# Order of work in a fused linear-attention and feed-forward layer: half-piece evacuations, Gram behind the feed-forward product, a second map spread over four slots

**Profiler page.** How to read it: one execution, slowest core, us unless ns; L and a number is a source line. 1 busy time by engine, 2 the same in 40 slices (tenths; PEclk the granted TensorE clock), 3 DMA queues, 4 the chain that set the end, 5 groups by cost and what they waited for, 6 DMA issues and landing times.

```text
span 545.8 us, 9413 instructions; the slowest of 8 cores (541.5 to 545.8 us)
## 1 busy us (share of the span) xinstructions
PE 403.7 (74%) x2624; PEld 190.3 (35%) x2624; DVE 268.7 (49%) x307; ACT 318.9 (58%) x462; POOL 312.4 (57%) x524
## 2 busy tenths in 40 slices
PE   0345797777748777888697799666987988978751
PEld 0344454433323333433243344322432433433320
DVE  2444567656766653544656555352644454343121
ACT  1666578854635353677567587834757665555541
POOL 4677675652422456656777766623676666665643
PEclk9999999998979997999898999967998998989977
DMA  8999984425453366847564745641474584774331
GB/s 213 217 257 251 262 251 154 154 61 162 121 108 86 92 195 140 221 147 193 136 212 102 211 117 176 142 130 19 104 248 119 154 216 154 152 239 116 114 99 77
DMA packets 80419, 86.24 MB, mean 158 GB/s; under 512 B 55280, under 2 KB 63472, under 8 KB 80368
## 3 DMA queue, kind: packets, MB, share of 16 engines
q1 hardware_dynamic: 73104, 63.85, 42.7%
q10 hardware_dynamic: 4608, 16.78, 9.2%
q0 software_dynamic: 2656, 5.01, 6.3%
HBM read 60.88 MB, written 16.91 MB: 143 GB/s over the span
## 4 chain that ended last, share of the span: by engine, by line
issue 23%; PE 21%; DVE 16%; ACT 13%; POOL 13%; DMA 11%; ACTq 1%; POOLq 1%; DVEq 1%; SPq 0%
PE PS_H L456 11%; DMA first<-x 6%; DVE big_aq L745 6%; POOL r_s L349 6%; PE PS_A L456 5%; POOL ve_s L347 4%; DMA wk_b<-wk 3%; ACT junk_b L895 3%; DVE kf_b L686 2%; PE PS_G L456 2%; PE PS_K L456 2%; ACT junk_b L886 2%; ACT junk_b L904 2%; ACT exq_b L845 2%; DMA rdbc_b<-rden_scratch 2%
## 5 line engine op out<-in xcount | busy, mean ns | idle before, releaser
L456 PE MATMUL PS_H<-big_wt,xn2t_b 128*128 128x512 bf16 x512 | 124.8, 399 | 18.2 <-ACT big_aq L878 10.4
L349 POOL TENSOR_TENSOR r_s<-ve_s,pw_s 128x1 f32<-128x1 f32 x128 | 75.3, 589 | 19.0 <-POOL ve_s L347 0.2
L745 DVE SCALAR_TENSOR_TENSOR big_aq<-PS_A,r_s,xb_b 128x1024 f32<-128x1024 f32 x24 | 30.8, 1284 | 110.6 <-POOL r_s L349 110.6
L347 POOL TENSOR_SCALAR ve_s<-ss_s 128x1 f32<-128x1 f32 x96 | 34.4, 358 | 84.9 <-ACT junk_b L904 54.3
L456 PEld LDWEIGHTS PS_H<-big_wt,xn2t_b 128*128 128x128 bf16 x512 | 50.8, 102 | 89.3 <-issue 39.3
L456 PE MATMUL PS_A<-big_a,qf_b 128*128 128x512 bf16 x256 | 62.2, 399 | 13.1 <-DVE big_aq L745 13.1
L904 ACT ACTIVATE junk_b<-big_aq,nm_s 128x1024 bf16<-128x1024 f32 x32 | 36.7, 1147 | 56.2 <-DVE big_aq L745 56.2
L347 POOL TENSOR_SCALAR ve_s<-ag_s 128x1 f32<-128x1 f32 x32 | 25.8, 808 | 72.0 <-DVE ag_s L679 71.5
L886 ACT ACTIVATE junk_b<-big_aq,nm_s 128x1024 bf16<-128x1024 f32 x32 | 36.8, 1149 | 38.6 <-POOL nm_s L380 38.6
L694 DVE SCALAR_TENSOR_TENSOR qf_b<-exq_b,qf_b 128x1024 bf16<-128x1024 bf16 x32 | 45.1, 1409 | 21.4 <-ACT exq_b L845 21.3
L834 ACT ACTIVATE kf_b<-PS_K 128x1024 bf16<-128x1024 f32 x32 | 32.6, 1020 | 35.2 <-PE PS_K L456 35.2
(11 more groups left out here) (92 smaller groups left out, 665.0 us busy)
## 6 DMA issues: line engine op xcount, KB each, us to landing
first<-x ACTq DMA_DIRECT2D x32, 512.0 KB, 5.7
xb_b<-x SPq DMA_DIRECT2D x32, 512.0 KB, 3.9
y<-big_aq SPq DMA_DIRECT2D x32, 512.0 KB, 2.9
rdbc_b<-rden_scratch SPq DMA_DIRECT2D x16, 512.0 KB, 7.5
xb_b<-wt SPq DMA_DIRECT2D x8, 512.0 KB, 10.8
xb_b<-wo SPq DMA_DIRECT2D x8, 512.0 KB, 7.8
big_a<-a POOLq DMA_DIRECT2D x1, 2048.0 KB, 40.1
big_aq<-a POOLq DMA_DIRECT2D x1, 2048.0 KB, 72.6
```

What stands on the lines that cost most here:

```text
L347: small(e.tensor_scalar(ve, var, scale, float(EPS_LN), ALU.mult, ALU.add))
L349: return e.tensor_tensor(dst, ve, pw_s[:], ALU.pow)
L456: return e.matmul(out, lhsT, rhs, start=start, stop=stop, skip_group_check=True)
L745: e.scalar_tensor_tensor(x1_b[g % 5], ps_att(g)[:], r2_s[g % 2][:], xb_b[xb_index(g) % 3][:], ALU.mult, ALU.add).then_inc(v_x1, 1)
```

**Timings so far.**

| what | value |
|---|---|
| profiled execution | 547.61 us, span of the slowest core 545.8 us |
| spans of the cores | 541.5 to 545.8 us |
| TensorE busy | 403.7 us (74%) |
| VectorE busy | 268.7 us (49%) |
| ScalarE busy | 318.9 us (58%) |
| GpSimd busy | 312.4 us (57%) |
| chain that ended last | issue 23%, TensorE 21%, VectorE 16%, ScalarE 13%, GpSimd 13%, DMA 11% |

**Task.**

```python
x = x + LN(attn(LN(x)))          # LN: no gain, eps 1e-5
x = x + LN(ffn(LN(x)))
def attn(x):                     # 16 heads of 64, no softmax
    q, k, v = x_h @ Wq_h, x_h @ Wk_h, x_h @ Wv_h
    qf, kf = elu(q) + 1, elu(k) + 1
    kv, z = kf.T @ v, kf.sum(0)              # over the 2048 rows of a sequence
    return concat_h((qf @ kv) / (qf @ z + 1e-6)) @ Wo
def ffn(x):                      # weights 1024 x 1024
    return tanh(x @ W @ A1 @ A2 + bias)
```

**Modification.**

- The copies of W @ A1 pieces and of their product with A2 are made in halves of 512 columns, with a semaphore step for each half; VectorE's list has the first half ahead of kf, the second behind it, and qf behind both.
- TensorE's list has k_feat ahead of gram in slots below 24, and ffn ahead of gram above; ffn is split in halves, and from tile 22 on odd tiles use PS_K.
- The last four key tiles of the second sequence go to s = 6 to 9, four query steps in pairs to s = 4 and 5, the Gram copy and its transpose to s = 11, kv_t to s = 12, and the eight map pieces to s = 12 to 15.
- scale_q is split in halves over two slots; for the first block it moves from slot 19 to slots 21 and 22.
- On GpSimd, from s = 0 on, norm1 comes behind rstd4, rstd2 and shift4.
- The identity and Wk are loaded as float32 on the SyncE queue ahead of the staged weights and cast by VectorE, in place of casting loads by GpSimd; the staging buffers move on by one.

```diff
 def k_tile(T):
     if 0 <= T < B0 + 4:
         return T
-    return T - 4 if B0 + 8 <= T < B0 + 12 else None
+    return T - 2 if B0 + 6 <= T < B0 + 10 else None
 def q_at(T):
...
-    return T - 16 if 28 <= T < 48 else None
+    if s in (4, 5):
+        return [2 * s + 4, 2 * s + 5]
+    return [s + 8] if 8 <= s < 24 else []
...
+def scale_at(T):
+    s = T - B0
+    if T in (21, 22):
+        return 0, T - 21
+    return (s // 4 + 1, s % 4 - 2) if 0 <= s < 28 and s % 4 >= 2 else None
+def kv_at(T):
+    s = T - B0
+    if T < B0:
+        return 0, [2 * (T - 19), None, 2 * (T - 19) + 1] if 19 <= T < 23 else [None] * 3
+    return 1, {12: [None, None, 0], 13: [1, None, 2], 14: [3, None, 4], 15: [5, 6, 7]
+               }.get(s, [None] * 3)
...
+    def ps_ffn(g):
+        return PS_K if g >= NG - 10 and g % 2 else PS_H
 # GpSimd, per slot
-                if k_tile(T + 1) is not None:
+                if T < B0 and k_tile(T + 1) is not None:
                     norm1(k_tile(T + 1))
...
                     shift4(s - 3)
+                if T >= B0 and k_tile(T + 1) is not None:
+                    norm1(k_tile(T + 1))
 # TensorE
             def q_half(i, h):
...
-                        e.wait_ge(v_q, i)
+                if i:
+                    e.wait_ge(v_q, 2 * i - 1 + h)
...
+                if T < NT:
+                    t1(T)
+                if b_tile(T) is not None:
+                    attend(s)
+                if FIRST_Q <= T < FIRST_Q + NCH:
+                    q_half(T - FIRST_Q, 0)
+                if FIRST_P <= T < FIRST_P + NCH:
+                    p_half(T - FIRST_P, 0)
+                if T == 18 or s == 12:
+                    kv_t(seq)
+                if kvs[0] is not None:
+                    kv_piece(seq, kvs[0])
+                if steps:
+                    q_step(steps[0])
+                if b is not None and T >= B0:
+                    den(b, s)
+                if FIRST_Q <= T < FIRST_Q + NCH:
+                    q_half(T - FIRST_Q, 1)
+                if FIRST_P <= T < FIRST_P + NCH:
+                    p_half(T - FIRST_P, 1)
+                if b_tile(T - 2) is not None:
+                    ffn_half(s - 2, 0, b)
+                if kvs[1] is not None:
+                    kv_piece(seq, kvs[1])
+                if b_tile(T - 2) is not None:
+                    ffn_half(s - 2, 1, b)
+                if kvs[2] is not None:
+                    kv_piece(seq, kvs[2])
                 if T < B0:
+                    if k_tile(T) is not None:
+                        k_feat(k_tile(T))
                     if last is not None:
                         gram(last)
                 else:
                     if last is not None:
                         gram(last)
+                    if k_tile(T) is not None:
+                        k_feat(k_tile(T))
 # VectorE, per slot, new order
+   gram_out; kf(T-1) from s = 0 on; stats1(T+1); recip; q_out/p_out(.., 0);
+   kf(T-1) below slot 24; kv_out(kvs[0]); resid; q_out/p_out(.., 1); qf; scale_q(half);
+   kv_out(kvs[1]); finish(s-3); kv_out(kvs[2]); second qf
```

More of the change, by code:

```diff
@@ L33, in k_tile @@
         return T
-    return T - 4 if B0 + 8 <= T < B0 + 12 else None
+    return T - 2 if B0 + 6 <= T < B0 + 10 else None
 def q_at(T):
+    s = T - B0
     if 11 <= T < 23:
-        return T - 11
-    return T - 16 if 28 <= T < 48 else None
+        return [T - 11]
+    if s in (4, 5):
+        return [2 * s + 4, 2 * s + 5]
+    return [s + 8] if 8 <= s < 24 else []
 def den_at(T):
@@ L48, in den_at @@
         return 0
-    if s == 13:
-        return 4
-    return s // 4 + 1 if s >= 0 and s % 4 == 0 and s <= 24 and s != 12 else None
+    return s // 4 + 1 if s % 4 == 0 and 0 <= s <= 24 else None
+def scale_at(T):
[4 more added lines that the diff above has]
+def kv_at(T):
+    s = T - B0
+    if T < B0:
+        return 0, [2 * (T - 19), None, 2 * (T - 19) + 1] if 19 <= T < 23 else [None] * 3
+    return 1, {12: [None, None, 0], 13: [1, None, 2], 14: [3, None, 4], 15: [5, 6, 7]
+               }.get(s, [None] * 3)
 def b_tile(T):
@@ L78, in build_nc @@
     wv_b = A("wv_b", [128, D], BF16)
+    eye_f = A("eye_f", [128, 128], F32)
     eye_b = A("eye_b", [128, 128], BF16)
@@ L105, in build_nc @@
     junk_b = A("junk_b", [128, D], BF16)
-    bias_b = xb_b[NSTAGE % 3]
+    bias_b = xb_b[(NSTAGE + 1) % 3]
     den_s = A("den_s", [16, 512], F32)
@@ L162, in build_nc @@
         s_out = [sem(f"out_stored{i}") for i in range(5)]
-        s_w = {n: sem(f"loaded_{n}") for n in ("eye", "wk", "wq", "wv", "a1", "a2")}
+        s_w = {n: sem(f"loaded_{n}") for n in ("eye", "wq", "wv", "a1", "a2")}
         s_ta = [sem(f"xn_transposed{i}") for i in range(2)]
@@ L178, in build_nc @@
         v_const = sem("dve_const")
+        v_w = sem("dve_eye_wk")
         v_bn = sem("dve_bn")
@@ L223, in xb_index @@
         def xb_index(g):
-            return NSTAGE + 1 + g
+            return NSTAGE + 2 + g
         def wait_xb(e, n):
@@ L234, in _, with load_first @@
         def _(e):
+            def load_first():
+                e.dma_start(out=eye_f[:], in_=eye_d).then_inc(s_w["eye"], 16)
+                e.dma_start(out=xb_b[0][:], in_=wk_d).then_inc(s_xb[0], 16)
             def stage(n):
@@ L237, in stage @@
                     e.wait_ge(g_w, n - 2)
-                src = wt_d if n < NCH else wo_d
-                e.dma_start(out=xb_b[n % 3][:], in_=src[rows(n % NCH), :]).then_inc(s_xb[n % 3], 16)
+                elif n == 2:
+                    e.wait_ge(v_w, 2)
+                src, i = wt_d if n < NCH else wo_d, n + 1
+                e.dma_start(out=xb_b[i % 3][:], in_=src[rows(n % NCH), :]).then_inc(s_xb[i % 3], 16)
             def load_bias():
@@ L243, in load_bias @@
                 e.dma_start(out=bias_b[:], in_=bias_d.broadcast_to([128, D])
-                            ).then_inc(s_xb[NSTAGE % 3], 16)
+                            ).then_inc(s_xb[(NSTAGE + 1) % 3], 16)
             def load_b(g):
@@ L248, in load_b @@
                 if g < 2:
-                    e.wait_ge(g_w, n - 2)
+                    e.wait_ge(g_w, NSTAGE - 1 + g)
                 elif g == 2:
-                    e.wait_ge(v_p, NCH)
+                    e.wait_ge(v_p, 2 * NCH)
                 else:
@@ L294, in store @@
                 e.dma_start(out=y_d[rows(g), :], in_=x1_b[g % 5]).then_inc(s_out[g % 5], 16)
+            load_first()
             for n in range(3):
@@ L369, in centre @@
                 settle()
-                wait_xb(e, n)
+                wait_xb(e, n + 1)
                 dst = big_wt if n < NCH else wo_b
-                e.tensor_scalar(chunk(dst, n % NCH, D), xb_b[n % 3][:], nw_s[j][:], 1.0,
+                e.tensor_scalar(chunk(dst, n % NCH, D), xb_b[(n + 1) % 3][:], nw_s[j][:], 1.0,
                                 ALU.add, ALU.mult).then_inc(g_w, 1)
@@ L424, in norm3 @@
                                 ALU.mult, ALU.add).then_inc(g_xn2, 1)
-            load("eye", eye_b[:], eye_d)
-            load("wk", wk_b[:], wk_d)
             e.memset(pw_s[:], -0.5).then_inc(g_const, 1)
@@ L473, in k_feat @@
                     e.wait_ge(s_ta[g % 2], 16 * (t // 2 + 1))
-                if g == 0:
-                    e.wait_ge(s_w["wk"], 16)
-                else:
+                if g:
                     e.wait_ge(*k_free[0])
@@ L523, in kv_piece @@
                 for h in range(2):
-                    if c:
+                    if n:
                         e.wait_ge((a_kv, v_kv)[h], n)
@@ L529, in q_half @@
             def q_half(i, h):
[L530 to L534, removed]
-                        e.wait_ge(v_q, i)
+                if i == 0 and h == 0:
+                    e.wait_ge(s_w["a1"], 16)
+                    e.wait_ge(g_w, NCH)
+                if i:
+                    e.wait_ge(v_q, 2 * i - 1 + h)
                 for k in range(NCH):
@@ L539, in q_half @@
                            chunk(big_wt, k, D)[:, h * 512:(h + 1) * 512], k == 0, k == NCH - 1)
-                if h:
-                    r.then_inc(p_qp, 1)
+                r.then_inc(p_qp, 1)
             def p_half(i, h):
[L544 to L549, removed]
+                if i == 0:
+                    e.wait_ge(s_w["a2"], 16)
+                    e.wait_ge(v_q, 2 * NCH)
+                else:
+                    e.wait_ge(v_p, 2 * i - 1 + h)
                 for k in range(NCH):
@@ L553, in p_half @@
                            chunk(a2_b, k, D)[:, h * 512:(h + 1) * 512], k == 0, k == NCH - 1)
-                if h:
-                    r.then_inc(p_pp, 1)
+                r.then_inc(p_pp, 1)
             def q_step(i):
@@ L601, in attend @@
                 r.then_inc(p_a, 1)
[L603 to L615, removed]
@@ L617, in _, with ffn_half @@
-            e.wait_ge(s_w["eye"], 16)
+            def ffn_half(g, h, b):
+                if h == 0:
+                    e.wait_ge(s_t2[g % 2], 16 * (g // 2 + 1))
+                    if g == 0:
```

(132 more changed lines are left out.)

**Predicted.** Three stretches were taken to bound the kernel where the change acts: q slots, p slots and the second map. 547.7 - 5 - 9 - 14 - 4 (Gram and r2 orders) = about 516 us, range 502 to 530.

**After the run.** Change in run time: -3.2%.

The changed kernel took 532.42 us (median of 4 runs, 528.60 to 545.05) against 547.59 us (547.46 to 547.73) for the kernel before. Ratios here compare only runs in which neither die of four cores ran slower than the other, and where a profiled run had such a die, its stretches are medians of the other die's cores. The ratio is 0.9676 (95% interval 0.9622 to 0.9731), or 529.9 us: 17.7 us faster, where 31.6 us were forecast (516 us, range 502 to 530).

The account below looks back on a forecast made before the run.

Parts of the forecast that it names:

- The q slots (W @ A1): Slots making q pieces, about 7.3 us each: half copies ahead of qf break the loop; some six slots gain, 5 us.
- The p slots (the product with A2): Scaling two slots later in halves, Gram behind k_feat and half copies remove most of TensorE's 6.58 us idling and more: 9 us.
- The second map: Two slots between residuals at 344.33 and 381.72, 18.5 us too long; spreading eight map pieces over four slots gives 14 us.
- The slots from 391 us on turn on residual, squares and GpSimd's small steps, which stay: Late slots, from 391 us: no gain there from the second PSUM tile for the feed-forward product.
- Gram behind the feed-forward product on TensorE, and GpSimd's rstd2 (r2) ahead of norm1: Both order changes together, in eight slots, were to give 4 us.
- the danger that the forecast named: norm1 behind r4, r2, shift4 delays transposes and features about 4 us in each of eight slots: 566 us; slower, chance 0.04.

**Why the direction was right and half the size was not.**

**Main cause.** The kernel became faster, by 17.7 us (ratio 0.9676), because the first 24 slots became 21.8 us shorter. With only those slots changed, and all of slots 24 on as in the old kernel, it took 526.5 us by its ratio (0.9614): as much gain as the full change gives. Within them the copies in halves of 512 columns, ahead of the query features (qf) in VectorE's list, are the largest part: with whole copies behind qf put back and all else as changed, the first residual came 13.7 us later and the kernel took 0.9822 of the old time.

**Inside the range, by luck.** 529.9 us lie 0.1 us below the upper end of 502 to 530, and the interval (526.9 to 532.9) reaches over it. Two errors partly cancelled: the first 24 slots gained 21.8 us where 5 + 9 were forecast, and the slots behind them, all taken together, gained nothing (by the stretches they lost 0.8 us) where 14 + 4 were forecast.

**The q slots (W @ A1), 5 us forecast: right.** The forecast said that the copy of a piece waits behind qf and TensorE for the copy. On core 2 of each trace the seven steps between copies fell from 47.0 to 41.5 us, mostly 6.07 us each, near the 6.4 that ScalarE's work was put at; with whole copies they were 47.9 again.

**The p slots (the product with A2), 9 us forecast: too small, and its cause open in part.** From the last q copy to the last p copy, on core 2, the old kernel took 75.1 us, the changed one 61.0. The forecast had VectorE stand at the scaling of the first block until its broadcast landed, and expected the delay by two slots to cure most of that. With the scaling put back early, alone, the first residual came 2.7 us later, which is within the scatter, where about 8 us had been expected. This does not make the wait harmless in the old kernel; it is gone because the broadcast leaves earlier now, 2.2 us after the reciprocal (132.26 to 134.41 us) in place of 8.1, so that VectorE waited for it only 0.23 us on core 4 even at the early place. The later place and the earlier broadcast each take the wait away, and no run undid both. The halves are not what brought the broadcast forward in the main: with whole copies put back it left 3.2 to 5.3 us after the reciprocal on the eight cores, and there too SyncE's transpose, which stood between the two in the old kernel, stands ahead of both. Which change of order moved it, no run shows. With whole copies the p slots took 66.3 us on core 2, so 5.3 of the 14.1 us hang on the halves; k_feat ahead of Gram was not tested alone. The changed loads can have given little: with whole copies the first q copy stood at 66.0 us, in the old kernel at 65.6 (medians of 8 cores).

One p slot became longer, which the forecast did not have. The reciprocal of the first block now stands ahead of the copies and of kf in VectorE's list, and VectorE waits there for the denominators, 4.4 to 6.3 us on the eight cores, where it did not wait before:

```profile
132.26 0.55 DVE L761 RECIPROCAL rden_r<-den_r 128x64 bf16<-128x64 f32 x1 [6.30 <-DMA den_r<-den_s]
```

The step between p copies around it took 12.65 us on this core, 7.32 before, while the step ahead of it fell from 12.04 to 7.36. No run moved the reciprocal.

**The second map, 14 us forecast: right in place and nearly in size.** The forecast put 18.5 us too much on the one slot that made all eight map pieces. From s = 15 to 16 the time fell from 28.2 to 15.2 us. With the scaling whole it fell to 13.1, and s = 11 to 15, where the pieces went, was then no longer than before (39.3 for 39.4), though the Gram copy had also left that stretch. By these figures the step from s = 15 to 16 alone is worth 15.1 us.

**"The slots from 391 us on turn on residual, squares and GpSimd's small steps, which stay": the step that failed.** From s = 16 to 31 the changed kernel took 144.0 us in place of 136.5. The forecast counted the scaling of query features in halves only where it helped and did not follow it into the later blocks. There the second half comes a slot later, in the last slot of the block, behind the residual and qf in VectorE's list; attend for the next block's first tile, which TensorE used to run a slot ahead of its residual, needs all four pieces. So TensorE waits (15.7 us in four waits, the first at s = 12), and after a wait of 5.15 us it runs the attend mostly at half the clock, 6.12 us for 3.62. The steps over the blocks' borders to s = 20 and 24 are 13.0 us in place of 9.2. With the scaling whole again at its old place the stretch was 136.6 us and the kernel took 0.9478 of the old time, about 519 us: the split alone costs 10.8 us, most of the 13.9 us by which the gain fell short.

**Gram behind the feed-forward product on TensorE, and GpSimd's rstd2 (r2) ahead of norm1, 4 us forecast: wrong.** From s = 0 to 3 the gain was 0.5 us, from s = 3 to 11 there was a loss of 6.3. Undoing the order of Gram changed nothing (94.2 us either way), though it moved 10 us of TensorE's waits from transposes to kf; a wait that goes away in one row and comes up in another was no limit. With norm1 put first again s = 0 to 3 was 3.3 us longer and s = 3 to 11 2.3 us shorter. So the danger that the forecast named, that norm1 moved behind costs about 4 us in each of eight slots, did not come.

**What stays open** is s = 3 to 11: 89.3 to 94.2 us in every kernel with the new second half, 87.9 before and 88.2 with the first 24 slots changed alone. All of them share the query steps in pairs in s = 4 and 5, the key tiles in s = 6 to 9 and the Gram copy at the head of s = 11; single query steps in s = 4 to 7 can't be had with these key tiles, because the last key tiles overwrite columns that the last query step reads, and no run separated these.

**What to carry to other kernels.**

In an engine that works through its list in order, a small operation that another engine waits for belongs ahead of the large one that waits itself; copying in halves lets the next product start while the second half is still being made. The runs here undid the place in the list and the halving together (13.7 us up to s = 0) and do not say what each is worth alone. The other side of the same rule: a small operation that itself waits, put ahead of others, holds them up (here the reciprocal, up to 6.3 us). When an operation is moved later to shorten one wait, follow its last piece to the first reader in every later round: here a half moved by one slot cost 10.8 us, most of what the map in four slots had won. A wait that leaves one row of the trace and comes up in another shows that the limit is elsewhere.

**What was not expected of the hardware.**

A wait costs more than its length when it lets the clock fall: three attends behind a late scaling took 5.30, 6.12 and 6.32 us on one core, for 3.62 at full clock, so 6.9 us (5.30 + 6.12 + 6.32 - 3 x 3.62) beside their waits, while the one that had waited 1.02 us took 3.61. The kernel before shows it too: on core 4 two attends behind waits of 5.00 and 3.67 us took 5.78 and 5.38.

GpSimd's first small step of norm1 became shorter with no change to it. These are the groups of the page before and of the page after, each one 128 x 1 operation:

```profile
L347 POOL TENSOR_SCALAR ve_s<-ag_s 128x1 f32<-128x1 f32 x32 | 25.8, 808 | 72.0 <-DVE ag_s L679 71.5
```

```profile
L378 POOL TENSOR_SCALAR ve_s<-ag_s 128x1 f32<-128x1 f32 x32 | 13.2, 412 | 56.0 <-DVE ag_s L708 55.1
```

In the old order it ran beside kf, which reads two tensors in SBUF (1.08 us from 86.96, while kf ran from 86.77 to 87.99); in the new one it runs beside a half copy out of PSUM and takes 0.19 us (100.44). The Trainium skill, "SBUF — State Buffer", section "SBUF: two separate sides", says that VectorE and GpSimd share a port pair that is held for a whole instruction, by a VectorE operation with two SBUF inputs too; both traces agree, 1.08 against 0.19 us. The time is not won, though: kf now runs from 101.03 to 102.25 us beside a later small step of norm1, which takes 0.98 us where it took 0.19 in the old order (88.71):

```profile
101.31 0.98 POOL L386 TENSOR_SCALAR nm_s<-ag_s 128x1 f32<-128x1 f32 x1
```

From the first small step to norm1's large one it is 2.15 us now (100.44 to 102.59) and was 2.24 (86.96 to 89.20).

The eight cores, which took 87.9 to 88.4 us for s = 3 to 11 in the old kernel, took 88.5 to 99.2 in the changed one, with the same work and data of the same kind; no run here says why.
